# Edge sort with two bf16 keys, dense bias in three bf16 pieces, head sums on ScalarE, four dense units ahead of the sort

### What is the reference?

```python
out = (x @ Wv + bv).reshape(n, H, HD).transpose(1, 0, 2)
x1 = x[edges[0]]
x2 = x[edges[1]]
e = jnp.concatenate([x1, x2], axis=1) @ Ww + bw
e = e.reshape(-1, H, 2 * HD).transpose(1, 0, 2)
e = jax.nn.leaky_relu(e, 0.01)
w = (e @ Wa + ba)[..., 0]
mat = jnp.full((H, n, n), -jnp.inf, jnp.float32)
mat = mat.at[:, edges[0], edges[1]].set(w)
mat = jax.nn.softmax(mat, axis=-1)
```

### What was edited?

The sort keeps source and destination as two bf16 keys side by side, so that one matmul with a right side of 256 columns replaces one of 128 columns in f32, and VectorE makes two `spread` tiles. The one-hot tiles of the slot column are bf16 in four buffers, and VectorE makes two of eight, not one. The bias of the dense units is split into three bf16 rows, stored and loaded again, and added by one bf16 matmul with three rows. ScalarE sums the heads of the first ten units. Four units, not two, stand ahead of the sort on TensorE, and the rest are spread anew.

```diff
-        r_bw, r_bv0 = rows[0:1, 0:1024], rows[0:1, 1024:1536]
+        r_bw, r_bv0 = bias_b[:, 0:2 * D], bias_b[:, 2 * D:3 * D]
...
-                last = mm(b[:, 0:n], ones[0:1, :], bias, False, True)
+                last = mm(b[:, 0:n], ones_b[0:3, :], bias, False, True)
...
+            pool.wait_ge(params, PARAMS)
+            bias = pk("L0_gnn_biases")
+            op.link(nc.gpsimd.tensor_copy(bias_parts[:, 0, :], bias))
+            op.link(nc.gpsimd.tensor_tensor(bias_left[:], bias, bias_parts[:, 0, :], ALU.subtract))
+            op.link(nc.gpsimd.tensor_copy(bias_parts[:, 1, :], bias_left[:]))
+            nc.gpsimd.tensor_tensor(bias_parts[:, 2, :], bias_left[:], bias_parts[:, 1, :], ALU.subtract).then_inc(bias_split, 1)
...
-        spread = slot6.rearrange("p (b t r) -> p b t r", b=2, t=UN)
-        slot_one = slot7.rearrange("p (b t q) -> p b t q", b=2, t=UN)
+        HB = 4
+        spread = slot6.bitcast(BF16).rearrange("p (b t s r) -> p b t s r", b=2, t=UN, s=2)
+        slot_one = slot7.bitcast(BF16).rearrange("p (b t q) -> p b t q", b=HB, t=UN)
...
-        EARLY = 2
-        AFTER_GROUP = {1: 2, 2: 3, 4: 4, 5: 5, 7: 6, 8: 7, 10: 8, 11: 9}
+        EARLY = 4
+        AFTER_GROUP = {1: 4, 3: 5, 5: 6, 7: 7, 9: 8, 11: 9}
         SPLIT_AFTER = {0: 0, 1: 1, 3: 2, 4: 3, 6: 4, 7: 5, 9: 6, 10: 7, 11: 8}
-        KEY_BASE = 256.0
-        POOLED = UN - 1
+        BY_ACT = 10
+        POOLED = UN - 2
...
+            sp.wait_ge(bias_split, 1)
+            sp.dma_start(tab_bias.rearrange("k (p j) -> p k j", p=P), bias_parts[:]).then_inc(bias_stored, 16)
+            sp.wait_ge(bias_stored, 16)
+            sp.dma_start(bias_b[:], tab_bias).then_inc(bias_in, 16)
...
-            for w in (512, 512, 512, 256, 256, 256, 128, 128, 128):
-                mm(b[:, 0:w], zeros_r[:, 0:P], zeros_r[:, 0:w], True, True)
-            keep_clock(b, 3)
+            keep_clock(b, 6)
...
-            unit(0)
-            unit(1)
+            for u in range(EARLY):
+                unit(u)
...
-                    last = mm(sk[:, 0:P], slot_one[:, g % 2, j, :], spread[:, g % 2, j, :], t == 0, t == ET - 1)
+                    last = mm(sk[:, 0:2 * P], slot_one[:, g % HB, j, :], spread[:, g % 2, j].rearrange("p s r -> p (s r)"), t == 0, t == ET - 1)
...
+            def heads_of(u):
+                r, q, t = UNITS[u]
+                banks.drained(act, unit_name(u))
+                for h in range(4):
+                    last = nc.scalar.activation(prod_l[:, u % 2, h, :], prod_l[:, u % 2, h, :], ACT.Copy,
+                                                accum_out=lin0[:, r, t, 4 * q + h:4 * q + h + 1])
+                last.then_inc(lin_summed, 1)
...
+                if u < BY_ACT:
+                    heads_of(u)
...
-                if g >= 2:
-                    pool.wait_ge(sort_used, g - 1)
+                if g >= HB:
+                    pool.wait_ge(sort_used, g - HB + 1)
...
-            od.link(V.scalar_tensor_tensor(out=slo1, in0=dlo1, scalar=KEY_BASE, in1=slo1, op0=ALU.mult, op1=ALU.add))
...
+                if u >= 2:
+                    dve.wait_ge(lin_summed, min(u - 1, BY_ACT))
...
+                if u < BY_ACT:
+                    return None
                 banks.drained(dve, unit_name(u))
                 return V.tensor_reduce(lin0[:, r, t, 4 * q:4 * q + 4], prod_l[:, u % 2], AX, ALU.add)
...
-                        V.tensor_scalar(slot_one[:, g % 2, j, :], iota[:, 0:P], q_f[:, t:t + 1], None, ALU.is_equal)
-                    last = V.tensor_scalar(spread[:, g % 2, j, :], iota[:, 0:P], r_f[:, t:t + 1], slo1[:, t:t + 1],
-                                           ALU.is_equal, ALU.mult)
+                        V.tensor_scalar(slot_one[:, g % HB, j, :], iota_b[:], q_f[:, t:t + 1], None, ALU.is_equal)
+                    for s_, lo in enumerate((slo1, dlo1)):
+                        last = V.tensor_scalar(spread[:, g % 2, j, s_, :], iota_b[:], r_f[:, t:t + 1], lo[:, t:t + 1],
+                                               ALU.is_equal, ALU.mult)
...
-            b = banks.filled(dve, "sortk")[:, 0:P]
-            key_s, key_d = key_f[:, 0:P], key_f[:, P:2 * P]
-            od.link(V.tensor_scalar(key_d, b, 1.0 / KEY_BASE, -0.25, ALU.mult, ALU.add))
-            od.link(V.tensor_scalar(key_d, key_d, ROUND, None, ALU.add))
-            od.link(V.tensor_scalar(key_d, key_d, -ROUND, None, ALU.add))
-            od.link(V.scalar_tensor_tensor(out=key_s, in0=key_d, scalar=-KEY_BASE, in1=b, op0=ALU.mult, op1=ALU.add))
-            od.link(V.tensor_scalar(key_f, key_f, ROUND - 1.0, None, ALU.add))
-            od.link(V.tensor_scalar(key_f, key_f, -ROUND, None, ALU.add))
-            V.tensor_copy(key_b, key_f).then_inc(banks.free_of("sortk"), 1)
+            b = banks.filled(dve, "sortk")[:, 0:2 * P]
+            V.tensor_scalar(key_f, b, -1.0, None, ALU.add)
+            V.tensor_scalar(key_b, b, -1.0, None, ALU.add).then_inc(banks.free_of("sortk"), 1)
```

More of the change, by code:

```diff
@@ L185, in gnn_ffn_program @@
         xT = sb("xT", [P, KC, N])
-        zeros_r = sb("zeros_r", [P, 512], mybir.dt.float32r)
         xn2 = sb("xn2", [P, NT, D])
@@ L229, in gnn_ffn_program @@
         gate = sb("gate", [P, 16, 64])
-        rows = sb("rows", [1, 1552])
+        rows = sb("rows", [1, 16])
+        bias_left = sb("bias_left", [P, 12])
+        bias_parts = sb("bias_parts", [P, 3, 12], BF16)
+        bias_b = sb("bias_b", [3, 3 * D], BF16)
         bc = sb("bc", [P, 7, D])
@@ L268, in gnn_ffn_program @@
         sort_used = sem("sort_used")
+        lin_summed = sem("lin_summed")
+        bias_split = sem("bias_split")
+        bias_stored = sem("bias_stored")
+        bias_in = sem("bias_in")
         keys_stored = sem("keys_stored")
@@ L349, in gnn_ffn_program @@
         mixT = pk("L2_ffn_mixer_w").rearrange("p (c e) -> p c e", c=KC)
-        r_bw, r_bv0 = rows[0:1, 0:1024], rows[0:1, 1024:1536]
-        r_rb2, r_mixb = rows[0:1, 1536:1539], rows[0:1, 1540:1548]
+        r_bw, r_bv0 = bias_b[:, 0:2 * D], bias_b[:, 2 * D:3 * D]
+        r_rb2, r_mixb = rows[0:1, 0:3], rows[0:1, 4:12]
         BC = {nm: bc[:, j, :] for j, nm in enumerate(WIDE)}
@@ L361, in gnn_ffn_program @@
         tab_key = nc.dram_tensor("tab_key", (P, 2 * P), BF16, kind="Internal").ap()
+        tab_bias = nc.dram_tensor("tab_bias", (3, 3 * D), BF16, kind="Internal").ap()
         tab_w = dram("tab_w", (N * N + ST * P, H8))
@@ L916, in _ @@
             mm(b[:, 16:16 + NBK], ones_b[:], total_b, True, True).then_inc(banks.full_of("bucket"), 1)
-            pe.wait_ge(params, PARAMS)
             def unit(u):
                 r, q, t = UNITS[u]
+                if r == 1 and q == t == 0:
+                    pe.wait_ge(bias_in, 16)
                 if t == 0:
@@ L1162, in _ @@
             for g in range(ET // UN):
-                if g >= 2:
-                    pool.wait_ge(sort_used, g - 1)
+                if g >= HB:
+                    pool.wait_ge(sort_used, g - HB + 1)
                 for j in range(POOLED):
                     t = UN * g + j
-                    last = nc.gpsimd.tensor_scalar(slot_one[:, g % 2, j, :], iota[:, 0:P], q_f[:, t:t + 1], None, ALU.is_equal)
+                    last = nc.gpsimd.tensor_scalar(slot_one[:, g % HB, j, :], iota[:, 0:P], q_f[:, t:t + 1], None, ALU.is_equal)
                 last.then_inc(slot_hot, 1)
@@ L1197, in _ @@
             dve.wait_ge(consts_ready, 1)
-            V.tensor_copy(zeros_r[:], zeros[:])
             V.memset(ones_b[:], 1.0)
@@ L1264, in split_unit @@
                 b = banks.filled(dve, unit_name(u))
+                if u >= 1:
+                    banks.drained(dve, unit_name(u - 1))
                 V.tensor_tensor(left_f[:, u % 2, :], b, unit_part(u, 0), ALU.subtract).then_inc(pieces_made, 1)
@@ L1312, in _ @@
                     split_unit(SPLIT_AFTER[g])
-            b = banks.filled(dve, "sortk")[:, 0:P]
-            key_s, key_d = key_f[:, 0:P], key_f[:, P:2 * P]
-            od.link(V.tensor_scalar(key_d, b, 1.0 / KEY_BASE, -0.25, ALU.mult, ALU.add))
-            od.link(V.tensor_scalar(key_d, key_d, ROUND, None, ALU.add))
-            od.link(V.tensor_scalar(key_d, key_d, -ROUND, None, ALU.add))
-            od.link(V.scalar_tensor_tensor(out=key_s, in0=key_d, scalar=-KEY_BASE, in1=b, op0=ALU.mult, op1=ALU.add))
-            od.link(V.tensor_scalar(key_f, key_f, ROUND - 1.0, None, ALU.add))
-            od.link(V.tensor_scalar(key_f, key_f, -ROUND, None, ALU.add))
-            V.tensor_copy(key_b, key_f).then_inc(banks.free_of("sortk"), 1)
-            od.link(split_unit(len(SPLIT_AFTER)))
+            b = banks.filled(dve, "sortk")[:, 0:2 * P]
+            V.tensor_scalar(key_f, b, -1.0, None, ALU.add)
+            V.tensor_scalar(key_b, b, -1.0, None, ALU.add).then_inc(banks.free_of("sortk"), 1)
+            split_unit(len(SPLIT_AFTER))
             b = banks.filled(dve, "keyT")
@@ L1344, in _ @@
             od.link(split_unit(len(UNITS) - 1, True))
```

(8 more changed lines are left out.)

### What does the profiler show before the change?

The page is one execution under the profiler, slowest core; times in us unless marked ns, Lnnn a source line. Parts: engine busy times, 40 slices in busy tenths (PEclk is TensorE's granted clock), DMA queues, the critical chain, the costliest instruction groups (busy, mean ns, idle before and its releaser), DMA issues.

```text
span 1773.1 us, 23528 instructions
## 1 busy us (share of the span) xinstructions
PE 1651.2 (93%) x7277; PEld 934.7 (53%) x7307; DVE 884.8 (50%) x2162; ACT 500.7 (28%) x1586; POOL 647.0 (36%) x756
## 2 busy tenths in 40 slices
PE   6989999999898999999999998697899999999898
PEld 4634444445755646555556666442444555555555
DVE  8878887878835453344354157785523101111322
ACT  1124444447431413223231125110200111111234
POOL 5868788773232333333441814566200000000000
PEclk9999999999899999999998998899899999999999
DMA  8030101105413223222316744455326121310020
GB/s 317 1 104 25 60 25 30 50 14 133 128 48 129 78 82 91 58 82 64 83 38 139 267 146 144 136 149 162 105 72 218 61 88 47 101 62 22 6 67 18
DMA packets 119614, 161.76 MB, mean 91 GB/s; under 512 B 49497, under 2 KB 61721, under 8 KB 119154
## 3 DMA queue, kind: packets, MB, share of 16 engines
q1 hardware_dynamic: 93056, 115.43, 20.9%
q0 software_dynamic: 18592, 29.91, 6.3%
q10 hardware_dynamic: 7890, 15.44, 2.6%
HBM read 145.26 MB, written 15.47 MB: 91 GB/s over the span
## 4 chain that ended last, share of the span: by engine, by line
PE 81%; DVE 8%; DMA 4%; issue 3%; POOL 2%; ACT 2%; ACTq 0%; another core or an unknown queue 0%; DVEq 0%; POOLq 0%; SPq 0%
PE psum L374 79%; DMA arena<-tab_h,sd_t 1%; POOL ring L631 1%; DVE stats L471 1%; DMA ring<-tab_h,sd_t 1%; DVE ring L1306 1%; DVE xn L2074 0%; PE psum L1034 0%; DVE xn L2080 0%; DMA xT<-tab_h,sd_t 0%; POOL arena L631 0%; DVE xn L2093 0%; ACT xT L415 0%; DMA x<-in_x 0%; PE psum L405 0%
## 5 line engine op out<-in xcount | busy, mean ns | idle before, releaser
L374 PE MATMUL psum<-arena 128*128 128x384 f32 (+9 forms) x1804 | 313.8, 328 | 18.8 <-DVE arena L670 5.6
L374 PE MATMUL psum<-arena,ring 128*128 (+1 forms) x1478 | 321.2, 362 | 9.6 <-issue 6.2
L374 PE MATMUL psum<-xT,ring 128*128 128x384 f32 x928 | 308.7, 493 | 7.9 <-ACT xT L415 4.2
L374 PE MATMUL psum<-ring,arena 128*128 128x512 f32 (+1 forms) x570 | 263.0, 608 | 11.2 <-DVE ring L670 6.6
L374 PEld LDWEIGHTS psum<-arena 128*128 128x128 f32 (+5 forms) x1804 | 193.1, 152 | 148.0 <-issue 74.5
L374 PE MATMUL psum<-ring,xT 128*128 128x512 f32 x552 | 249.8, 605 | 1.3 <-issue 0.7
L374 PEld LDWEIGHTS psum<-xT,ring 128*128 128x128 f32 x928 | 177.0, 192 | 133.1 <-issue 16.3
L374 PEld LDWEIGHTS psum<-arena,ring 128*128 128x128 bf16 (+1 forms) x1504 | 137.5, 113 | 130.4 <-issue 29.3
L1085 ACT ACTIVATE ring<-ring 128x128 f32<-128x128 f32 x416 | 123.3, 297 | 173.3 <-DVE ring L1372 173.3
L374 PEld LDWEIGHTS psum<-ring,arena 128*128 128x128 f32 (+1 forms) x570 | 99.9, 188 | 134.9 <-issue 133.9
L374 PEld LDWEIGHTS psum<-ring,xT 128*128 128x128 f32 x552 | 104.3, 194 | 122.2 <-issue 119.3
(11 more groups left out here) (481 smaller groups left out, 1739.4 us busy)
## 6 DMA issues: line engine op xcount, KB each, us to landing
ring<-in_L_ffn_w SPq DMA_DIRECT2D x22, 1024.0 KB, 7.3
ring<-in_L_gnn_m_w SPq DMA_DIRECT2D x8, 1024.0 KB, 5.8
ring<-in_L_ffn_expert_weights SPq DMA_DIRECT2D x8, 1024.0 KB, 5.7
ring<-tab_key ACTq DMA_DIRECT2D x24, 256.0 KB, 3.1
ring<-in_L_gnn_Wv SPq DMA_DIRECT2D x5, 1024.0 KB, 5.1
tab_w<-xn SPq DMA_DIRECT2D x6, 768.0 KB, 14.9
ring<-in_L_gnn_Ww SPq DMA_DIRECT2D x4, 1024.0 KB, 17.3
ring<-in_L_gnn_wq SPq DMA_DIRECT2D x4, 1024.0 KB, 5.5
```

The costliest lines, as they stand in the source:

```text
L374: return nc.tensor.matmul(o, a, b, start=start, stop=stop)
```

### What were the times without the change?

| what | value |
|---|---|
| median of 3 runs | 1786.46 us (1783.32 to 1788.56) |
| the profiled execution, its own time | 1774.8 us |
| its span | 1773.1 us |
| mean granted TensorE clock | 0.974 |
| PE busy | 1651.2 us (93%) |
| DVE busy | 884.8 us (50%) |
| ACT busy | 500.7 us (28%) |
| POOL busy | 647.0 us (36%) |

### Did it help?

The edit cost 0.64% of the run time.

The changed kernel takes 1798.47 us (median of 15 runs, 1788.61 to 1808.5) against 1786.6 us (15 runs, 1782.59 to 1793.24): slower, at a ratio of 1.0064 with a 95% interval of 1.0048 to 1.0081, or 11.9 us. The profiled execution took 1804.75 us (span 1803.0, mean granted TensorE clock 0.954, before 0.974).

The account below looks back on a forecast made before the run. From about 26 to 107 us VectorE and TensorE were taken to share the limit. The terms 7.8 - 2.7 - 1.3 + 1.5 gave 5.3 us slower, so 1791.8 us, range 1776 to 1799.

Parts of the forecast that it names:

- The direction and the mechanism forecast: Whole kernel: slower by 5.3 us as VectorE makes two spread tiles per edge tile; chance of over 0.3% slower 0.45.
- The price of one spread tile: In the sort: each bf16 spread tile costs VectorE 0.235 us, 0.216 fixed; two take 0.47 us against 0.284 before.
- The end of the sort: Head of the kernel, before the tile loop: the sort was claimed to end about 7.8 us later.
- VectorE's one-hot and spread tiles: In the sort: second spread tiles add 17.9 us to VectorE, the second one-hot tile per group about 2 us.
- head sums off VectorE: Before the sort ends: nine head sums of 0.69 us leave VectorE, minus 6.2 us.
- waits for TensorE's work that fall away: In the head before the tile loop: some 5.8 us of waiting for TensorE was claimed to disappear.
- three cheaper bias rows: Behind the sort: bias rows fall from 1.12 to about 0.22 us each, three saving 2.7 us.
- a colder TensorE: First unit behind the sort: TensorE, idle between groups, may run it at its lower clock, plus 1.5 us.
- Behind the tile loop: In the 14.55 us piece after the tile loop: three cheaper bias rows save about 1.3 us.

### Why was the prediction right in its direction and what it missed?

The direction and the mechanism forecast, that VectorE alone would limit the sort and end it later, came true. The size did not: the kernel lost 11.9 us where 5.3 were forecast, and its 1798.47 us lie 0.5 us below the upper end of the range of 1776 to 1799 us.

**The main cause.** The kernel became slower because VectorE, which then alone limits the sort, makes two narrow bf16 one-hot tiles per edge tile instead of one in f32, and nearly all of the price of such an instruction is fixed. The shortest took 328 ns with 128 f32 columns, 293 ns with 128 bf16 columns, and 325 ns with 256 bf16 columns. With both tiles written by one instruction of 256 columns (the source's key left out) the kernel took 0.9944 of the time before, against 1.0064 for the whole change, and the tile loop started 22.8 us earlier than in the changed kernel. With the old sort put back and everything else kept it took 0.9966, with only the new sort put into the kernel before 1.0094. So the sort is the loss, the rest of the change a small gain.

The Trainium skill, "VectorE: DVE Perf Modes", section on the TRN2 errata (SBUF-source ops pay a fixed extra latency per instruction), says that many small tiles pay a fixed part per tile and a large one pays it once. The trace agrees: 32 ns for 128 more columns in one instruction, against some 230 ns from start to start for a second one.

**The price of one spread tile** was read from f32 instructions of 128 and 512 columns as 0.216 us fixed, and forecast as 0.235 us in all for bf16. Twelve of them took 2.83 us while GpSimd only issued DMAs; with 0.30 for the last one to finish that is 0.23 us from start to start. The number held, with some luck. The 0.284 us of the narrow f32 one was read while GpSimd ran tensor instructions, the wide one at 8.77 us while GpSimd was idle. Around a pause of GpSimd, at 52.92 us in the kernel before, seven narrow f32 ones took 1.88 us, or 0.27 each, and with that the same sum gives 0.20 us fixed. Beside GpSimd's tensor instructions twelve bf16 ones took 2.88 to 3.54 us, up to 0.295 us each. It is not the DMA traffic: the DMA share was 0.00 from 47.38 to 50.83 us, while twelve took 3.54 us. The forecast left this contention out for the new tiles.

**The end of the sort** was forecast 7.8 us later, and the unit behind the last group started 10.1 us later. By terms, from VectorE's timeline in both profiles (us; the forecast's terms add up to 7.9):

| term | forecast | measured |
|---|---|---|
| VectorE's one-hot and spread tiles (30.2 before, 51.5 after) | +19.9 | +21.2 |
| head sums off VectorE | -6.2 | -5.8 |
| waits for TensorE's work that fall away | -5.8 | -4.6 |
| VectorE starts on the sort earlier | 0 | -0.7 |

The tiles, with the contention in them, are 1.3 us of the miss. The head sums were counted as nine, but only eight stood ahead of VectorE's last spread tile. Of the waits only 2.2 us stood on VectorE inside the sort; 2.4 us more came because TensorE lagged 4.4 us behind VectorE's last tile before and 2.0 us after.

The Trainium skill, "GPSIMD Engine Reference", section Specifications, says that GpSimd shares its SBUF interfaces with VectorE and contends with instructions in a two-port performance mode or with two SBUF inputs. The trace agrees that tensor instructions of the two engines slow each other; which interface it is, and why the price moves between 2.88 and 3.54 us, no run here shows.

**Behind the sort** three cheaper bias rows (0.38 us each, where 0.22 was forecast) and a colder TensorE were forecast to give 1.2 us back. The last two units did save 1.5 us. The unit directly behind the last group ran in 5.25 us instead of 3.60, at a granted clock of 0.68 instead of 1.00; that is 1.65 us where 1.5 was forecast, and with its bias row 0.9 us. And 1.4 us came from a place that was not forecast. 1.0 of it is VectorE's last small steps before the loop, which now fall on GpSimd's first one-hot tiles for the loop: a copy of 48 columns took 0.62 us beside them, 0.19 us before. Together +0.8 us, not -1.2. Dummy matmuls ahead of the last group alone brought that unit back to 3.60 us and the loop 4.1 us forward; dummies in every gap kept the clock at 1.00 from 60 to 100 us and moved the last group by only 1.4 us. The clock adds to the loss, some 2.5 us at the last group and the unit behind it; it does not make it.

**Behind the tile loop** the forecast took 1.3 us off for three bias rows. This step failed. The first transpose came only 0.4 us sooner after the first dense matmul, with TensorE idle 2.62 us ahead of it, not 0.80: the score table's last load ended the wait, not TensorE. Then TensorE ran at a lower clock for a while, down to a granted 0.50 (nine transposes took 1.92 to 2.18 us in the chain of waits, 0.99 to 1.20 before), and by 468 us the delay had grown from the 9.7 us of the first dense matmul to 13.9 us. With both tiles in one instruction the clock stayed at 1.00 behind a similar pause of 2.06 us, and the same stretch gained 0.9 us. So this part is not a fixed cost of the change; what decides whether the clock falls there, no run shows.

The forecast of 1791.8 us was thus 6.7 us low. The end of the sort (2.3 us), the steps in front of the loop (2.0 us) and the stretch behind it (5.4 us in this one profile), less the 1.3 us by which the tile loop was shorter, make 8.4 us in the profile.

**What stays open** is the wait for a releaser that no record names. Behind the sort it is 12.7 us in the one profile with dummy matmuls in every gap and 8.2 us in two waits in the one with only the new sort. With the dummies ScalarE waited for an unnamed releaser too, 17.2 us, and both waits ended within 0.1 us of each other. The profile of the changed kernel has none behind the sort, but 21.6 us of them on VectorE between 1100 and 1157 us, as the profiles of all five experiments do, and that of the kernel before does not.

### What carries over to other kernels?

Before splitting a narrow VectorE instruction into two of a faster type, read two widths of the same form from the trace and take the fixed part out, with the other engines doing the same beside both: at 128 columns it is nearly everything, and a faster type saved 35 ns where a second instruction cost 230 ns or more. TensorE time saved beside an engine that is already about as busy buys idle time, and then some of TensorE's clock. A term taken off behind a wait needs the second-latest arrival of that wait looked up first.

### What did the runs show that I had not expected?

- VectorE and GpSimd slow each other on small SBUF tiles, and not always the same one: twelve bf16 tiles of 128 columns took 2.83 us without GpSimd's tensor instructions. Beside them they took 3.29 to 3.54 us from 26 to 57 us, where GpSimd's own took 0.62 us each, and 2.88 us at 75.85 us, where GpSimd's took 0.69.
- A loop that starts earlier can give it back at once: with the old sort kept, 7.1 us at the start of the loop were 2.7 us after its first eight tiles.
- A profile can hold a pause of 12.7 us on an engine whose named producers had finished, and one profile that lacks such pauses (the kernel before) makes a difference of 11.9 us in the medians look like 29.9.
